# A graph-attention kernel: x on two queues, the guards' signals divided, and another order of ScalarE's first rows

## What was changed

x's second and fourth quarters are issued from ScalarE's queue and the others from SyncE's. The signal guard_ready is divided: row_ready counts b_s and e_bias, guard_ready the remaining guard, and sc_ready tells VectorE of sc alone. The banks of the self terms are exchanged, so that head 0's stand in banks 0 and 1. ScalarE makes sc, head 0's row and head 0's two half exponentials of unit 0, and after them eb, head 1's row and head 1's exponential.

```diff
--- before.py
+++ after.py
@@ -172,7 +172,9 @@
         m4_turned = sem("m4_turned")
         diag_ready = sem("diag_ready")
         top4_ready = sem("top4_ready")
+        row_ready = sem("row_ready")
         guard_ready = sem("guard_ready")
+        sc_ready = sem("sc_ready")
         eb_ready = sem("eb_ready")
         floor_ready = sem("floor_ready")
         ea_c_ready = sem("ea_c_ready")
@@ -273,7 +275,7 @@
         @block.sync
         def _(sp):
             x_v = x.rearrange("(t p j) d -> p t (j d)", p=P, j=2)
-            for i in range(4):
+            for i in (0, 2):
                 w = NT // 4
                 sp.dma_start(xn[:, i * w:(i + 1) * w, :].rearrange("p (t j) d -> p t (j d)", j=2),
                              x_v[:, i * w // 2:(i + 1) * w // 2, :]).then_inc(x_loaded[i], 16)
@@ -443,7 +445,7 @@
 
             def self_terms(r):
 
-                nc.tensor.matmul(ps[:, (6, 7, 0, 1)[r], :], v_wide[:, r // ROUNDS, :],
+                nc.tensor.matmul(ps[:, (0, 1, 6, 7)[r], :], v_wide[:, r // ROUNDS, :],
                                  xT_all[:, r % ROUNDS * GW:(r % ROUNDS + 1) * GW],
                                  start=True, stop=True).then_inc(ea_summed, 1)
 
@@ -656,6 +658,11 @@
             act.dma_start(kc, att_w.rearrange("h d f -> d h f")).then_inc(w_loaded, 16)
             act.dma_start(att_b.rearrange("p h s f -> p (h s f)"),
                           att_v.rearrange("h a -> (h a)").partition_broadcast(P)).then_inc(w_loaded, 16)
+            x_v = x.rearrange("(t p j) d -> p t (j d)", p=P, j=2)
+            for i in (1, 3):
+                w = NT // 4
+                act.dma_start(xn[:, i * w:(i + 1) * w, :].rearrange("p (t j) d -> p t (j d)", j=2),
+                              x_v[:, i * w // 2:(i + 1) * w // 2, :]).then_inc(x_loaded[i], 16)
             for r in range(NG):
                 act.wait_ge(xT_made, r + 1)
                 nc.scalar.activation(xT_all[:, r * GW:(r + 1) * GW], ps[:, r % 2, :], ACT.Copy
@@ -670,6 +677,8 @@
                                   for c0, c1 in (((0, GW), (GW, BW)) if h in cuts(n) else ((0, BW),))):
                     if n and c0 == 0:
                         act.wait_ge(raw_made, HEADS * (n - 1) + h + 1)
+                    if n == 0 and h == 1:
+                        second_row()
                     nc.scalar.activation(e_half(h)[:, c0:c1], ea_row[:, b % 2, h, c0:c1], ACT.Exp,
                                          bias=e_bias[:, h, u:u + 1], scale=sc[:, h, u:u + 1]).then_inc(e_made, 1)
 
@@ -708,17 +717,26 @@
                 normalise(att_chain[g], NORM, att_normed, g + 1, att_high, parts_a, g * LT, LT, piece,
                           g % 2 * LT)
 
-            act.wait_ge(guard_ready, 1)
-            nc.scalar.activation(sc[:], b_s, ACT.Exp)
-            nc.scalar.activation(eb[:], b_c, ACT.Exp, bias=guard[:, 4:5]).then_inc(eb_ready, 1)
-            for h in range(HEADS):
+            act.wait_ge(row_ready, 1)
+            nc.scalar.activation(sc[:], b_s, ACT.Exp).then_inc(sc_ready, 1)
+
+            def first_row(h):
+
                 act.wait_ge(ea_summed, ROUNDS * (h + 1))
-                bank = 6 * (1 - h)
-                last = nc.scalar.activation(ea_row[:, 0, h, :],
-                                            ps[:, bank:bank + 2, :].rearrange("p b n -> p (b n)"),
-                                            ACT.Exp, bias=guard[:, h:h + 1])
-            last.then_inc(ea_made, 1)
-            act.wait_ge(eb_ready, 1)
+                bank = 6 * h
+                nc.scalar.activation(ea_row[:, 0, h, :], ps[:, bank:bank + 2, :].rearrange("p b n -> p (b n)"),
+                                     ACT.Exp, bias=guard[:, h:h + 1]).then_inc(ea_made, 1)
+
+            def second_row():
+
+                act.wait_ge(guard_ready, 1)
+                nc.scalar.activation(eb[:], b_c, ACT.Exp, bias=guard[:, 4:5]).then_inc(eb_ready, 1)
+                first_row(1)
+                act.wait_ge(ea_made, 2)
+
+            first_row(0)
+            act.wait_ge(row_ready, 2)
+            act.wait_ge(sc_ready, 1)
             act.wait_ge(ea_made, 1)
 
             for n in range(UNITS):
@@ -878,12 +896,13 @@
                 nc.vector.tensor_scalar(b_c[:, h, :], ab[:, 2 * h + 1, :], top4[:, 2 * h:2 * h + 1], LOWEST,
                                         ALU.add, ALU.max)
             link(nc.vector.tensor_tensor(guard[:, 10:12], tops[:, :, 0], tops[:, :, 1], ALU.add))
-            nc.vector.tensor_scalar(b_s, b_c, 87.0, None, ALU.min)
+            nc.vector.tensor_scalar(b_s, b_c, 87.0, None, ALU.min).then_inc(row_ready, 1)
+            dve.wait_ge(row_ready, 1)
+            nc.vector.tensor_scalar(e_bias[:], b_s, -1.0, -1.0, ALU.mult, ALU.add).then_inc(row_ready, 1)
             link(nc.vector.reduce_max(guard[:, 9:10], guard[:, 10:12], AX.X))
-            nc.vector.tensor_scalar(e_bias[:], b_s, -1.0, -1.0, ALU.mult, ALU.add)
             link(nc.vector.tensor_scalar(guard[:, 6:7], guard[:, 9:10], -TOP, 0.0, ALU.add, ALU.max))
             nc.vector.tensor_scalar(guard[:, 4:5], guard[:, 6:7], -1.0, None, ALU.mult).then_inc(guard_ready, 1)
-            dve.wait_ge(eb_ready, 1)
+            dve.wait_ge(sc_ready, 1)
             nc.vector.reciprocal(floor_r[:], sc[:]).then_inc(floor_ready, 1)
 
             dve.wait_ge(floor_ready, 1)
```

## The program it belongs to

```python
# layer 0: attention over two heads of 64 features
conv = einsum('nd,hdf->hnf', x, kernels)
a_self  = einsum('hnf,hf->hn', conv, att_kernels[:, :F])
a_neigh = einsum('hnf,hf->hn', conv, att_kernels[:, F:])
scores = elu(a_self[:, :, None] + a_neigh[:, None, :])
p = softmax(scores + mask, axis=-1)              # mask leaves the neighbours in adj
x = layernorm(x + concat_heads(p @ conv))
x = layernorm(x + (adj.T @ x) / adj.sum(0)[:, None])
x = layernorm(x + x @ w_self + (adj @ x) @ w_agg)
x = layernorm(x + pair_norm(relu(x @ w + adj @ (x @ w) + x @ w_self)))
```

## Where the time went without the edit

| | |
|---|---|
| median of 3 runs | 881.77 us (881.65 to 881.77) |
| the profiled execution | 882.42 us, its span 880.6 us |
| TensorE busy | 790.8 us, 90% of the span |
| VectorE busy | 533.2 us, 61% |
| ScalarE busy | 462.2 us, 52% |
| GpSimd busy | 459.2 us, 52% |
| VectorE, ScalarE, GpSimd busy from 80 to 180 us | 98.0, 80.9, 98.1 us of 100 |
| granted TensorE clock | 0.969 |

### One profiled run, no edit

How to read it: one execution, slowest core, us unless ns; L and a number is a source line. 1 busy time by engine, 2 the same in 40 slices (tenths; PEclk the granted TensorE clock), 3 DMA queues, 4 the chain that set the end, 5 groups by cost and what they waited for, 6 DMA issues and landing times.

```text
span 880.6 us, 12205 instructions
## 1 busy us (share of the span) xinstructions
PE 790.8 (90%) x4542; PEld 342.8 (39%) x4542; DVE 533.2 (61%) x913; ACT 462.2 (52%) x661; POOL 459.2 (52%) x332
## 2 busy tenths in 40 slices
PE   6589898988789888998889999999999999999982
PEld 6111222212112121221113888885555554444442
DVE  4799999999999999999995252423112120000017
ACT  2778888779687796877964222121131222221244
POOL 1799999999899998998986011100001000000002
PEclk9799999999999998999999999999999999999996
DMA  9748989998879691540000265649567475574402
GB/s 163 85 63 136 102 98 112 122 149 132 88 153 95 102 115 24 130 110 1 1 0 13 74 182 130 177 110 191 96 139 149 95 161 125 100 172 111 95 0 96
DMA packets 249987, 92.40 MB, mean 105 GB/s; under 512 B 199312, under 2 KB 244048, under 8 KB 249936
## 3 DMA queue, kind: packets, MB, share of 16 engines
q1 hardware_dynamic: 236848, 74.75, 37.7%
q0 software_dynamic: 12672, 16.78, 20.8%
q10 hardware_dynamic: 416, 0.20, 0.1%
HBM read 89.59 MB, written 18.91 MB: 123 GB/s over the span
## 4 chain that ended last, share of the span: by engine, by line
PE 50%; DVE 25%; ACT 9%; issue 8%; POOL 5%; DMA 2%; POOLq 0%; SPq 0%; DVEq 0%; ACTq 0%
PE ps L576 25%; DVE xring L909 16%; PE ps L523 13%; ACT ps L673 7%; DVE ps L902 6%; PE ps L483 4%; POOL xring L389 4%; PE ps L491 2%; DMA xn<-in_x 2%; ACT xn L697 1%; PE ps L611 1%; PE ps L612 1%; PE ps L597 1%; PE ps L598 1%; PE ps L586 1%
## 5 line engine op out<-in xcount | busy, mean ns | idle before, releaser
L389 POOL TENSOR_TENSOR xring<-xring,mring 128x512 f32<-128x512 f32 (+1 forms) x256 | 400.5, 1598 | 20.4 <-DVE xring L909 19.5
L673 ACT ACTIVATE ps<-ea_row,e_bias,sc 128x512 f32<-128x512 f32 (+1 forms) x398 | 339.4, 892 | 87.2 <-DVE xring L909 87.0
L909 DVE SCALAR_TENSOR_TENSOR xring<-ea_row,floor_r,ps 128x1024 f32<-128x1024 f32 x256 | 317.7, 1278 | 6.1 <-DVE ps L902 0.5
L483 PE MATMUL ps<-xring,convx 128*64 128x512 f32 x1024 | 259.2, 628 | 60.5 <-POOL xring L389 54.2
L483 PEld LDWEIGHTS ps<-xring,convx 128*64 128x64 f32 x1024 | 64.1, 139 | 244.4 <-POOL xring L389 137.4
L376 POOL TENSOR_TENSOR rstd<-var,minus_half 128x4 f32<-128x4 f32 (+1 forms) x20 | 22.7, 1136 | 228.0 <-DVE var L931 228.0
L491 PE MATMUL ps<-xring,eb 128*32 128x512 f32 x1024 | 139.9, 619 | 0.0
L523 PE MATMUL ps<-parts_a,stream 128*128 128x257 f16 x1024 | 114.1, 274 | 0.0
L576 PE MATMUL ps<-stream,ea_row 128*128 128x512 fp8e4 x512 | 113.0, 379 | 0.0
L576 PE MATMUL ps<-stream,parts_a 128*128 128x512 fp8e4 x512 | 113.0, 379 | 0.0
L523 PEld LDWEIGHTS ps<-parts_a,stream 128*128 128x128 fp8e4 x1024 | 99.9, 98 | 14.2 <-issue 0.8
(11 more groups left out here) (111 smaller groups left out, 376.0 us busy)
## 6 DMA issues: line engine op xcount, KB each, us to landing
stream<-adj SPq DMA_DIRECT2D x7, 2048.0 KB, 10.2
adj<-in_adj POOLq DMA_DIRECT2D x10, 1024.0 KB, 17.4
adj<-in_adj POOLq DMA_DIRECT2D x10, 512.0 KB, 12.3
ea_row<-a_rows SPq DMA_DIRECT2D x6, 512.0 KB, 5.2
xn<-in_x SPq DMA_DIRECT2D x4, 512.0 KB, 9.1
out<-xn SPq DMA_DIRECT2D x8, 256.0 KB, 2.1
stream<-adj SPq DMA_DIRECT2D x1, 1536.0 KB, 7.7
adj<-in_adj POOLq DMA_DIRECT2D x4, 256.0 KB, 15.2
```

The source lines that it names most:

```text
L389: nc.gpsimd.tensor_tensor(rest, rest, mask_of(n, cols), ALU.mult).then_inc(p_made, 1)
L483: last = nc.tensor.matmul(ps[c * F:(c + 1) * F, 4 + h, :], convx[:, u, h, :], xring[:, n % XB, r * GW:(r + 1) * GW], start=u == 0, stop=u ...
L673: nc.scalar.activation(e_half(h)[:, c0:c1], ea_row[:, b % 2, h, c0:c1], ACT.Exp, bias=e_bias[:, h, u:u + 1], scale=sc[:, h, u:u + 1]).then ...
L909: nc.vector.scalar_tensor_tensor(out=xring[:, n % XB, h * BW:(h + 1) * BW], in0=ea_row[:, b % 2, h, :], scalar=floor_r[:, h, u:u + 1], in1 ...
```

## Expected

The prediction took the wait for x's last quarter to bound the start and GpSimd to be close to saturated after 46.40 us. It summed 881.77 - 2.0 - 0.2 = 879.6 us, range 877.6 to 882.0.

## Measured

Slower: a run takes 0.61% more time than it did.

| | before | after |
|---|---|---|
| median | 881.77 us (881.50 to 882.14, 5 runs) | 887.45 us (886.25 to 887.84, 4 runs) |
| ratio to before | 1 | 1.0061 (95% interval 1.0049 to 1.0073) |
| span of the profiled execution | 880.6 us | 885.6 us |
| features complete on VectorE | 22.64 us | 26.01 us |
| VectorE's first instruction of unit 0 | 29.71 us | 31.32 us |

By the medians the kernel is 5.7 us slower; the interval of the ratio is 4.3 to 6.4 us. A fifth execution of the changed kernel, of 3210.09 us, is left out of its row.

A forecast was written before the change was run, and what follows sets the result against it.

The forecast's parts named there:

- A second queue should give x a larger share: Start of the kernel, loading x beside the adjacency casts: last quarter at 13 to 15 us, features 1 to 3 us sooner.
- the last quarter bounds the features: Start of the kernel: it waits for x, whose last quarter lands at 17.49 us; last features reach VectorE at 22.64.
- VectorE begins about 1.5 us sooner: After the features: one row of about 1.05 us and the eb exponential leave VectorE's path; 0.3 us counted by unit 1.
- The eb signal moves about 2.4 us behind the guards: ScalarE's new order: eb comes later, and with it GpSimd's scaling of 3.75 us and first mask multiply.
- GpSimd can catch up in its 1.65 us of idle: GpSimd before 46.40 us: its idle lets it catch up, so the ScalarE reordering alone is worth about nothing.
- The sum: Whole kernel: 881.77 - 2.0 - 0.2 = 879.6 us, with most of the x gain surviving.
- The way to a slower time, at 883.8 us: Casts lose bandwidth, late second mask block holds GpSimd some 3 us; less idle, 2 us more. Chance of slower: 0.11.

## Afterwards

### Why the prediction was wrong

The time was forecast to fall by 2.2 us to 879.6 us and rose by 5.7 us to 887.45 us. The main cause is that the second quarter of x landed at 13.15 us instead of 8.09: with x on two queues alone the kernel took 885.74 us against 882.04, 3.7 us of the 5.7. The remaining 2.0 us come from ScalarE's new order, which makes eb, and with it GpSimd's start, late: alone it took 884.00 us. Here eb is the set of exponentials by which GpSimd scales features before its first mask multiply.

**"A second queue should give x a larger share": this failed.** The last quarter was estimated at 13 to 15 us and the features 2 us sooner; the quarter landed at 17.5 us as before, and the features ended 3.4 us later, at 26.01 instead of 22.64 us. The four quarters landed at 5.1, 8.1, 13.2 and 17.5 us before, and at 5.2, 8.0, 13.1 and 17.5 us after. x gained no share from the adjacency casts, whose first four transfers took a median of 15.2 us from issue to landing before and 15.1 after. The landings follow the order of issue: SyncE issues its two quarters at 0.75 and 1.28 us, ScalarE's come at 1.85 and about 2.4 because two loads of weights stand ahead of them. As SyncE now issues the first and third quarters, the third took the second's landing time. TensorE takes the quarters in order, idled 5.99 us for the second and had the third already. With the first and second on SyncE's queue and the third and fourth on ScalarE's, the kernel took 882.00 us against 882.04, so the loss is the place in the order and not the queue.

The Trainium skill, page "DMA: Bandwidth & Descriptors", section "Issuing engines are not separate DMA queues", says that DMAs started by different engines run on the same 16 DMA engines and that issuing from several saves only the sequencer's time to start them. The trace agrees: the last landing stayed at 17.5 us. Not even issue time was saved, as the last quarter's issue began at 2.35 us on one queue and at about 2.4 us on two. The same page's section "Queues, rings and completion order" has each DMA engine go round-robin between the queue rows that have work, which would give x on two rows the larger share that was forecast. The measured landings do not bear that out here.

**That the last quarter bounds the features: the row was right, its reading too narrow.** The chain before showed only the quarter waited for last. That the second quarter too was waited for (TensorE idle until 8.09 us) was in the timeline, and no term of the sum priced a later second quarter.

**"VectorE begins about 1.5 us sooner": right.** Counted from the features it was 1.75 us with the order alone. By unit 1, where 0.3 us of this was expected to be left, it was still 0.96 us (32.64 - 22.97 against 33.27 - 22.64). This lead did not help, as VectorE then waited for TensorE.

**"The eb signal moves about 2.4 us behind the guards": right in kind and nearly in size.** It was 2.1 us, and GpSimd's first multiply 1.9 us.

**That GpSimd can catch up in its 1.65 us of idle: this failed.** The idle, before its ninth multiply, did not shrink but grew to 2.41 us with the order alone. More than half of it was not slack, since GpSimd's own start set its end: GpSimd's multiplies of unit 0 released TensorE, TensorE worked through units 0 and 1 and made a transpose, this released VectorE's copy behind unit 3, and VectorE's unit 4 released GpSimd. From TensorE's first attention product to the transpose it took 7.9 us before and 8.2 us with the order alone. VectorE's wait for the transpose was 0.61 us before and 3.69 us with the order alone. Two runs show the link. With eb made ahead of head 0's row, GpSimd's first multiply was back at 32.27 us and the kernel took 881.73 us. With the late eb kept but VectorE's copy moved behind unit 6, the idle vanished and it took 881.49 us. The same move in the kernel before gave 882.11 us, so the moved copy is no gain by itself; it lets the late start be absorbed. It left 0.76 us of the 1.65 us, the part that VectorE's own pace sets.

**The sum** was also not consistent with its steps. A signal 2.4 us late less 1.65 us of idle leaves 0.75 us to pay, yet the order was put at about nothing and a further 0.2 us was taken off without a reason. With the order alone the kernel was 2.0 us slower.

**The way to a slower time, at 883.8 us**, was that the casts lose bandwidth and the second mask block holds GpSimd. Its 2 us do not follow from the 3 us of waiting less 1.65 us of idle that it names, which is 1.35 us. What it describes did not happen: GpSimd issued its third cast at 36.06 us, close behind the scaling that ran from 32.35 us for 3.75 us. The kernel became slower by a way that the prediction did not name.

### What to carry to other kernels

Splitting a load over issuing engines does not by itself bring it sooner; list the order in which the consumer takes the pieces and keep the order of issue the same, over all queues together. Before idle time of an engine is counted as room to catch up, follow what ends it: if the chain leads back to that engine's own earlier work, a delay shifts the idle instead of filling it. Where such a chain exists, a signal that starts the engine at its head goes ahead of other work: here an exponential of 0.3 us, made 2.1 us later, cost 2.0 us, and nothing measurable once the chain was cut by moving the copy.

### What the runs showed of the hardware

- Four 512 KB transfers issued about 0.5 us apart landed at 5.1, 8.1, 13.2 and 17.5 us with one queue, and at 5.2, 8.0, 13.1 and 17.5 us with the last two issues from ScalarE's queue, in the order of issue and whichever quarter they carried. TensorE's waits in the other profiles put the second at up to 8.9 us and the last between 17.1 and 18.1 us, so the shift of the second quarter by 5 us is far outside what one profile differs from another. What keeps them in this order beside the casts was not tried.
- After the idle of 5.99 us TensorE worked slowly, although the granted clock reads 1.00 (the level of 2.4 GHz) in every stretch from 5 to 23 us. The two groups of four transposes at 13.15 and 15.82 us took 1.11 and 1.06 us, those from 18.29 us on 0.60 us. In the kernel before the same shows behind an idle of 1.02 us: 1.12 and 1.06 us at 8.09 and 10.99 us, 0.60 us from 13.35 us on. With x on two queues alone the second group, at 16.01 us, took 0.75 us, and the third began at 17.50 us instead of 18.29, which is the 0.8 us between the features of the two profiles, 25.21 and 26.01 us. What sets the length of this slow stretch was not tried.
- At the start of attention the granted clock did fall. TensorE, idle for 8.33 us in the kernel before, worked on unit 0 at a granted clock of 0.50 (the level of 1.2 GHz) from 35 to 39 us and had 1.00 from 41 us on. Its first eight products took 3.68 us, the next eight of the same line 1.94 us. This is part of the 7.9 us between its first product and the transpose that VectorE waits for.
